# Adjacency-sum operands, split order and store placement in a three-layer graph kernel

## The edit

Seven edits. The buffers T and S/x1 swap places in SBUF, so that x1 and S start at 64 modulo 128 bytes and T at 0. The store of a graph's y is issued by the DMA queue's program one turn later, behind the next graph's loads. One 128x64 matmul of zeros goes ahead of m1. Of the seven products m5 and m3 change places, so m5 is last. p3 loops over the halves of the nodes outside and the features inside. The split of S3 moves from the first norm to the next step, behind the sums S2 and S4, and the other splits of S and the sum c11 move ahead of x3. In the second norm VectorE does the sums and moments of all four tiles with only the first two y, and the last two y come behind the split of h; ScalarE interleaves the last two splits of T with it.

```diff
--- before.py
+++ after.py
@@ -54,17 +54,17 @@
         w_both = sb("w_both", [P, 4, KF, 2, F], F32R)
         w_hi, w_lo = w_both[:, :, :, 0, :], w_both[:, :, :, 1, :]
         adj_hi, adj_lo = pair("adj", [P, RING, T, N])
-        x1_hi, x1_lo = pair("x1", [P, T, F])
         s2_hi, s2_lo = pair("s2", [P, T, F])
 
-        S_hi, S_lo = pair("S", [P, 4, 2, P])
+        T_hi, T_lo = pair("T", [P, 4, 2, N // 2])
 
 
         inv_rows = sb("inv_rows", [P, T], F32)
         std1 = sb("std1", [P, T], F32)
 
         xT_hi, xT_lo = pair("xT", [P, T, F])
-        T_hi, T_lo = pair("T", [P, 4, 2, N // 2])
+        x1_hi, x1_lo = pair("x1", [P, T, F])
+        S_hi, S_lo = pair("S", [P, 4, 2, P])
 
         x2_hi, x2_lo = pair("x2", [P, KF, N])
         x3_hi, x3_lo = x2_hi, x2_lo
@@ -289,16 +289,15 @@
                     sp.wait_ge(adj_tile_split[1][k], 1)
 
             load(2, third_adj_free, third_rows_free)
-            sp.wait_ge(y_ready, T)
-            sp.dma_start(out[0], v2[:, :, :]).then_inc(stored, DMA)
             with sp.Fori(3, NB) as i:
                 load(i, lambda half: sp.wait_ge(T_ready, (i - 2) * 4),
                      lambda: sp.wait_ge(rows_ready, i * T))
 
-                sp.wait_ge(y_ready, (i - 1) * T)
-                sp.dma_start(out[i - 2], v2[:, :, :]).then_inc(stored, DMA)
-            sp.wait_ge(y_ready, (NB - 1) * T)
-            sp.dma_start(out[NB - 2], v2[:, :, :]).then_inc(stored, DMA)
+                sp.wait_ge(y_ready, (i - 2) * T)
+                sp.dma_start(out[i - 3], v2[:, :, :]).then_inc(stored, DMA)
+            for b in (NB - 3, NB - 2):
+                sp.wait_ge(y_ready, (b + 1) * T)
+                sp.dma_start(out[b], v2[:, :, :]).then_inc(stored, DMA)
 
             for j in range(T):
                 sp.wait_ge(y_ready, (NB - 1) * T + j + 1)
@@ -444,6 +443,7 @@
                     return three_passes(pe, acc, st[1], mv[1], False, True)
 
                 pe.wait_ge(x1_split, at(new, T, 2))
+                pe.matmul(bank_b[T - 1][:, N - 64:N], zeros[:, 0:P], zeros[:, 0:64], start=True, stop=True)
                 product(m1, x1_block(0, low), adj_block(low, left)).then_inc(m1_done, 1)
                 pe.wait_ge(x1_split, at(new, T, T))
                 product(m2, x1_block(0, high), adj_block(high, left)).then_inc(m2_done, 1)
@@ -451,29 +451,31 @@
                 pe.wait_ge(S_split, at(new, 4, 1 - 8))
                 product(m7, S_block(S3), T_block(T3))
                 product(m4, x1_block(1, high), T_block(T4))
+                pe.wait_ge(S_split, at(new, 4, 2 - 8))
+                product(m6, S_block(S2), T_block(T2)).then_inc(m6_done, 1)
                 pe.wait_ge(S_split, at(new, 4, 3 - 8))
-                product(m6, S_block(S2), T_block(T2)).then_inc(m6_done, 1)
-                product(m5, S_block(S1), T_block(T1)).then_inc(m5_done, 1)
-                pe.wait_ge(S_split, at(new, 4, 4 - 8))
                 pe.wait_ge(c11_added, at(new, 1, -1))
                 product(m3, S_block(S4), adj_block(high, right)).then_inc(m3_done, 1)
+                pe.wait_ge(S_split, at(new, 4, 4 - 8))
+                product(m5, S_block(S1), T_block(T1)).then_inc(m5_done, 1)
 
             def p3(new, by_seven=False):
 
                 g_hi, g_lo = g_of(new)
 
                 order = (1, 0) if by_seven else (0, 1)
-                for f in range(KF):
-                    cols = slice(f * P, (f + 1) * P)
-
-                    for side in (slice(0, N // 2), slice(N // 2, N)):
-                        for n, k in enumerate(order):
-                            if f == 0:
-                                pe.wait_ge(g_split, at(new, KF, n + 1))
+
+                for side in (left, right):
+                    for n, k in enumerate(order):
+                        if side is left:
+                            pe.wait_ge(g_split, at(new, KF, n + 1))
+                        for f in range(KF):
+                            cols = slice(f * P, (f + 1) * P)
                             mm = three_passes(pe, bank_x2(new)[f][:, side],
                                               (w_hi[:, 1, k, cols], w_lo[:, 1, k, cols]),
                                               (g_hi[:, k, side], g_lo[:, k, side]), n == 0, n == KF - 1)
-                    mm.then_inc(p3_done, 1)
+                            if side is right and n == KF - 1:
+                                mm.then_inc(p3_done, 1)
 
             def p4(old):
 
@@ -733,25 +735,23 @@
             def x3_in_place(f):
                 relu_in_place(f, bank_a[f], b2_col, x3_hi_ready)
 
-            def norm2(old, tiles=range(T), nxt=None):
+            def norm2(old, tiles=range(T)):
 
                 for j in tiles:
                     act.wait_ge(moments2_ready, at(old, T, j + 1))
                     act.activation(std2[:, j:j + 1], moments2[:, j, 1:2], ACT.Sqrt,
                                    bias=eps_col[:, :]).then_inc(std2_ready, 1)
-                    if nxt is not None and j < T - 1:
-                        row_sum(nxt, j)
 
             def step(new, last=False, ahead=True, by_seven=True):
                 old, nxt = before(new), before(new, -1)
                 x3(old, 0)
                 if by_seven:
                     split_S(new, S1)
+                    split_S(new, S2)
+                    split_S(new, S4)
                 x3_in_place(0)
                 if by_seven:
-                    split_S(new, S2)
                     copy_m1(new)
-                    split_S(new, S4)
                 x3(old, 1)
                 x3_in_place(1)
                 if by_seven:
@@ -769,9 +769,14 @@
                 x2(new, 0)
                 x2(new, 1)
                 if not last:
-                    for i in range(4):
-                        split_T(nxt, i)
-                    norm2(old, nxt=nxt)
+                    split_T(nxt, 0)
+                    split_T(nxt, 1)
+                    for j in range(T):
+                        norm2(old, range(j, j + 1))
+                        if j < T - 1:
+                            row_sum(nxt, j)
+                        if j < 2:
+                            split_T(nxt, 2 + j)
                     h(nxt)
                     row_sum(nxt, T - 1)
                     s2(new)
@@ -992,7 +997,6 @@
                         sum_S(new, S3)
                     if j == T + 1:
                         sum_S(new, S1)
-                        split_S(new, S3)
                     if a == 0:
 
                         dve.wait_ge(rows_ready, at(new, T, T))
@@ -1040,48 +1044,79 @@
                 dve.wait_ge(x3_hi_ready, at(old, KF, f + 1))
                 sub_hi(x3_lo[:, f, :], bank_a[f][:, :], x3_hi[:, f, :]).then_inc(x3_split, 1)
 
+            def sum_v2(old, a, banks=bank_b):
+                if a == 0:
+
+                    dve.wait_ge(x1b_ready, at(old, T, T))
+                    if old is not LAST:
+
+                        dve.wait_ge(stored, at(old, DMA, DMA))
+                dve.wait_ge(p7_done, at(old, T, a + 1))
+                dve.tensor_tensor(v2_of(old)[:, a, :], banks[a][:, 0:F], x1b[:, slot(old), a, :],
+                                  ALU.add).then_inc(v2_ready, 1)
+
+            def stats_2(old, a):
+                dve.wait_ge(v2_ready, at(old, T, a + 1))
+                dve.bn_stats(stats2[:, a, :], v2_of(old)[:, a, :]).then_inc(stats2_ready, 1)
+
+            def moments_2(old, a):
+
+                dve.wait_ge(eps_set, 1)
+                dve.wait_ge(stats2_ready, at(old, T, a + 1))
+                dve.bn_aggr(moments2[:, a, :], stats2[:, a, :]).then_inc(moments2_ready, 1)
+
+            def rstd_2(old, b):
+                dve.wait_ge(std2_ready, at(old, T, b + 1))
+                dve.reciprocal(rstd2[:, b:b + 1], std2[:, b:b + 1]).then_inc(rstd2_ready, 1)
+
+            def y(old, b):
+                dve.wait_ge(rstd2_ready, at(old, T, b + 1))
+                dve.tensor_scalar(v2_of(old)[:, b, :], v2_of(old)[:, b, :], moments2[:, b, 0:1], rstd2[:, b:b + 1],
+                                  ALU.subtract, ALU.mult).then_inc(y_ready, 1)
+
             def norm2(old, turns=range(T + 1), banks=bank_b):
 
                 for j in turns:
                     a, b = j, j - 1
-                    if a == 0:
-
-                        dve.wait_ge(x1b_ready, at(old, T, T))
-                        if old is not LAST:
-
-                            dve.wait_ge(stored, at(old, DMA, DMA))
                     if a < T:
-                        dve.wait_ge(p7_done, at(old, T, a + 1))
-                        dve.tensor_tensor(v2_of(old)[:, a, :], banks[a][:, 0:F], x1b[:, slot(old), a, :],
-                                          ALU.add).then_inc(v2_ready, 1)
+                        sum_v2(old, a, banks)
                     if b >= 0:
-                        dve.wait_ge(std2_ready, at(old, T, b + 1))
-                        dve.reciprocal(rstd2[:, b:b + 1], std2[:, b:b + 1]).then_inc(rstd2_ready, 1)
+                        rstd_2(old, b)
```

(40 more changed lines are left out.)

## The program it belongs to

```python
# L0
h = x @ W0 + b0
v = (adj @ h) / adj.sum(-1, keepdims=True)
x1 = layernorm(x + v)                       # over the 256 features
# L1: three graph layers
x2 = relu(adj @ (x1 @ W1) + b1)
x3 = relu(adj @ (x2 @ W2) + b2)
out = adj @ (x3 @ W3) + b3
y = layernorm(x1 + out)
```

## Baseline

| what | value |
|---|---|
| median of 3 runs | 573.67 us (573.2 to 574.07) |
| the profiled execution's own time, and its span | 572.1 us, 570.3 us |
| TensorE matmul busy | 542.2 us, 95% of the span, 4081 matmuls |
| VectorE / ScalarE / GpSimd busy | 450.0 us (79%) / 355.7 us (62%) / 351.9 us (62%) |
| granted TensorE clock, mean | 0.994 |
| mean of a 128x256 matmul of p4 (x2 by W2), 100 to 540 us | 277 ns |
| mean of a 128x256 matmul of p6 (x3 by W3), same stretch | 281 ns |
| mean of a 128x256 matmul of m2 (x1 by adj), lo and hi passes | 281 ns |
| VectorE waiting on ScalarE's in-place relu, 100 to 540 us | 17.2 us in 30 waits |
| ScalarE waiting on the DMA of adj, 100 to 540 us | 11.5 us in 12 waits |

### Its profile

The page is one execution under the profiler, slowest core; times in us unless marked ns, Lnnn a source line. Parts: engine busy times, 40 slices in busy tenths (PEclk is TensorE's granted clock), DMA queues, the critical chain, the costliest instruction groups (busy, mean ns, idle before and its releaser), DMA issues.

```text
span 570.3 us, 12001 instructions
## 1 busy us (share of the span) xinstructions
PE 542.2 (95%) x4081; PEld 516.0 (90%) x4081; DVE 450.0 (79%) x1271; ACT 355.7 (62%) x916; POOL 351.9 (62%) x337
## 2 busy tenths in 40 slices
PE   8999699999999999988999999799999999999896
PEld 7899699999998999988999999799999989899896
DVE  5875988888878888767887887678888887888847
ACT  5766357485675847748477574675748567574542
POOL 3749409669293884928849295492966929388100
PEclk9999799999999999999999999999999999999999
DMA  8430070512507033070330705106051150700001
GB/s 331 168 112 1 8 252 1 199 62 56 202 2 259 1 106 155 2 259 0 104 154 1 257 0 195 64 1 257 0 200 58 53 206 1 258 2 38 1 2 74
DMA packets 14589, 58.47 MB, mean 103 GB/s; under 512 B 1744, under 2 KB 2256, under 8 KB 12752
## 3 DMA queue, kind: packets, MB, share of 16 engines
q1 hardware_dynamic: 13824, 55.58, 26.6%
q10 hardware_dynamic: 720, 2.36, 1.1%
HBM read 49.55 MB, written 8.39 MB: 102 GB/s over the span
## 4 chain that ended last, share of the span: by engine, by line
DVE 27%; PE 24%; issue 15%; ACT 13%; POOL 11%; DMA 9%; SPq 1%; DVEq 0%; POOLq 0%; ACTq 0%
DMA adj_raw<-in_adjT 9%; POOL w_raw L1235 6%; PE bank_a L204 5%; POOL adj_lo L1217 5%; PE bank_a L206 5%; PE bank_a L205 5%; ACT T_hi L577 3%; PE bank_b L204 3%; PE bank_b L205 3%; PE bank_b L206 3%; DVE h_lo L848 3%; DVE v L1065 3%; DVE stats L1062 3%; DVE x L1015 3%; ACT std L740 2%
## 5 line engine op out<-in xcount | busy, mean ns | idle before, releaser
L1217 POOL TENSOR_TENSOR adj_lo<-adj_raw,adj_hi 128x512 fp32r<-128x512 f32 x56 | 70.8, 1296 | 161.5 <-DVE S_lo L848 153.4
L204 PE MATMUL bank_b<-h_hi,adj_hi 128*128 128x256 f32 (+1 forms) x256 | 73.2, 286 | 5.6 <-DVE h_lo L848 5.6
L1247 POOL TENSOR_TENSOR T_lo<-w_raw,T_hi 128x512 fp32r<-128x512 f32 x56 | 71.8, 1313 | 0.0
L205 PE MATMUL bank_b<-h_lo,adj_hi 128*128 128x256 f32 (+1 forms) x256 | 71.5, 279 | 0.0
L206 PE MATMUL bank_b<-h_hi,adj_lo 128*128 128x256 f32 (+1 forms) x256 | 71.5, 279 | 0.0
L647 ACT ACTIVATE std<-moments,eps_col 128x1 f32<-128x1 f32 x64 | 18.8, 293 | 82.0 <-DVE moments L1028 78.9
L848 DVE TENSOR_TENSOR x_lo<-bank_a,x_hi 128x512 fp32r<-128x512 f32 x62 | 42.8, 690 | 30.2 <-ACT bank_a L714 29.6
L204 PE MATMUL bank_b<-s_hi,adj_hi 128*128 128x256 f32 x232 | 64.9, 280 | 0.0
L206 PE MATMUL bank_b<-s_hi,adj_lo 128*128 128x256 f32 x232 | 64.7, 279 | 0.0
L205 PE MATMUL bank_b<-s_lo,adj_hi 128*128 128x256 f32 x232 | 64.7, 279 | 0.0
L1065 DVE TENSOR_SCALAR v<-v,moments,rstd 128x256 f32<-128x256 f32 x64 | 58.4, 912 | 0.6
(11 more groups left out here) (190 smaller groups left out, 2078.8 us busy)
## 6 DMA issues: line engine op xcount, KB each, us to landing
adj_raw<-in_adjT SPq DMA_DIRECT2D x29, 512.0 KB, 5.7
adj_rows<-in_adj SPq DMA_DIRECT2D x14, 1024.0 KB, 9.4
xT_raw<-in_xT SPq DMA_DIRECT2D x15, 512.0 KB, 6.6
out_y<-v SPq DMA_DIRECT2D x15, 512.0 KB, 2.9
x_raw<-in_x SPq DMA_DIRECT2D x14, 512.0 KB, 7.4
w_raw<-in_w SPq DMA_DIRECT2D x1, 768.0 KB, 13.7
adj_raw<-in_adjT ACTq DMA_DIRECT2D x1, 512.0 KB, 6.1
x_raw<-in_x ACTq DMA_DIRECT2D x1, 512.0 KB, 8.0
```

The lines of the kernel that those rows point to most:

```text
L204: pe.matmul(acc, st[0], mv[0], start=start, stop=False)
L205: pe.matmul(acc, st[0], mv[1], start=False, stop=False)
L1217: pool.tensor_tensor(adj_lo[:, s, k, :], adj_raw[:, k, :], adj_hi[:, s, k, :].bitcast(F32), ALU.subtract).then_inc(adj_split, 1)
L1247: pool.tensor_tensor(T_lo[:, i, :, :], T_raw[:, i, :, :], T_hi[:, i, :, :].bitcast(F32), ALU.subtract).then_inc(T_split, 1)
```

## Measured

Slower: a run takes 7.5% more time than it did.

The changed kernel takes 619.09 us (median of 10 runs, 610.78 to 626.47) against 573.78 us (572.01 to 574.75): slower by 45.3 us, ratio 1.075, interval 1.0705 to 1.0796. The profiled execution took 620.0 us, its span is 618.2 us.

The account below looks back on a forecast made before the run. The prediction took TensorE, busy for 542 of 570 us, to bound the kernel. Its terms, 8 + 2.5 + 0.7 - 1.2 - 2, gave +8 us, shaded to +6, so 579.5 us, range 568 to 588.

Parts of the forecast that it names:

- p3's order: At p3, both feature blocks end together, so ScalarE's four relus start late and the second norm about 0.8 us later.
- The order of the second norm: In the second norm, one y moved behind h gives h about 0.5 us; the first norm's chain ends about 0.8 us later.
- The S3 split holding m7: At the seven products, S3's split behind S2 and S4 delays m7; at loop turns about 2.5 us more.
- The layout, the store and the zeros: New places of x1 and S gain 1.2 us, earlier adj loads perhaps 2 us; the zeros cost 0.7 us.

## Afterwards

### Why the prediction was wrong: the side was right, half of the loss was not in it

The measured 619.1 us has two main causes of about equal size, and the prediction of 579.5 us (568 to 588) had only the second, at less than half its size. In what follows, y is the instruction that normalizes a tile in the second norm, and v2 is the sum that it works on. The numbers on single instructions are from one profiled execution of each kernel.

- **The main cause, which the prediction put at nothing: y stands still behind GpSimd.** y waits while GpSimd works. In the kernel before, the first y of every ordinary step starts 1.2 us ahead of GpSimd's 128x256 sums, on a 128x512 subtraction, and is over just after that ends (1.4 us in all). The new order of the S splits lets GpSimd's run of work start 2.6 us instead of 1.5 us ahead of TensorE's p6, so the same y starts on the 128x256 sums, and in some steps it does not end until GpSimd has run out of work: 9.85, 8.30 and 7.93 us, where 0.4 us is enough with GpSimd idle. TensorE then idles for 6.6 to 8.3 us at its next product, and its granted clock halves. With two waits added so that GpSimd pauses, and nothing else changed, the kernel took 595.7 us: 23.4 us of the 45.3 us. With the order of S and of the seven products alone put back, no such y was left after the first step in the profiled execution, and the kernel took 594.5 us (589.4 to 600.6); with that order alone in the kernel before it took 592.6 us (587.3 to 602.8), with two y of 8.1 and 8.2 us. The later start of the second norm, from p3's order, pushes the same way: with p3's order alone put back one long y was left and the kernel took 605.6 us.
- **The order of the second norm: the right place, a term too small.** The prediction said that taking one y out ahead of the split of h gives h 0.5 us, and that the first norm, and with it x1's split, comes late because the second norm starts late and that y comes back behind h: about 0.6 us a step, 8 us in all. The late start is not needed for the loss, and h gained nothing: the norm's order alone, in the kernel before, costs 1.3 us a step, 17 us in all (592.2 us against 575.0 us). VectorE took 13.3 to 13.5 us instead of 12.1 to 12.3 us from the second norm's first sum to the first norm; the split of h ended 0.2 us later after that sum, not 0.5 us sooner, and the work behind it took 3.65 us instead of 2.6 us, with two y of 0.69 and 1.21 us where one of 0.97 us stood. TensorE's wait for x1's split went from 4.5 to 15.3 us, while its wait for h only turned into an equal one for v2. In the changed kernel an ordinary step is 1.7 us longer.
- **p3's order: x2's relus came late as said, but the long steps don't hang on it.** The prediction let the whole chain begin with x2's relus and so the second norm 0.8 us late. That came out: the second norm started 2.9 us instead of 2.1 us after p7's first matmul, and TensorE waited 0.2 to 1.0 us at p0 for v2. But with p3's order put back the ordinary steps stayed at 35.6 to 35.8 us: the wait only moved on to x1's split. The 13.5 us that this run saved (605.6 us) went with two of the three long y.
- **The S3 split holding m7: right.** In most ordinary steps TensorE waits about 0.25 us for S, where it waited only at the turns of the loop; the order of S alone lengthens an ordinary step by 0.4 us. At the two turns the prediction had 2.5 us more in all. With the order of S alone the steps with a turn took 39.4 and 40.6 us instead of 37.3 and 37.6 us, 5.1 us more in all or 4.3 us over the ordinary lengthening, and the granted clock was 0.50 for a while in both, so this term was somewhat small.
- **The layout, the store and the zeros: not isolated.** The matmuls that read adj with x1 or S took 280 to 283 ns in the kernel before and, at the full clock, 277 to 280 ns in the changed one. At 3 to 4 ns on 18 matmuls a step and 1 to 2 ns on the other 24 that would be an estimated 0.1 us a step, the size that the prediction gave it. ScalarE's waits for the DMA of adj (11.5 us) went to none, as was said, but what that is worth was not measured, and the zeros' matmul had no run of its own either.
- **What could have been read before.** The kernel before has one y of 7.54 us, in its first step, with TensorE waiting 5.3 us for v2 and its clock at half; and the mean of that group was 912 ns where the same operation in the first norm takes 415 ns. The prediction took these as fixed durations, where they are waits for GpSimd that depend on when y starts.

It stays open why a y that starts on the 128x256 sums is let in at once in one step and not in the next: in the changed kernel, starts 0.02, 0.17 and 0.60 us into a sum were over within 1.01 us, while starts 0.05, 0.23 and 0.60 us into one were not.

### What to carry to other kernels

A VectorE instruction whose duration in the trace varies between a few fixed values, as y did between 0.40, 0.61, 0.97 and 1.40 us in the kernel before, may be waiting for another engine, and then a reordering that shifts one of the two against the other reprices it; look at its maximum, not only its mean. Where VectorE and GpSimd get in each other's way, give GpSimd's stream a pause at the point where VectorE's instruction must get in, and keep TensorE's supply from hanging on it. An off-path instruction that is moved to give one chain room (y out from ahead of h) goes ahead of another chain: here TensorE's wait for h was up to 0.4 us a step, and the one for x1's split that it opened was 1.2 to 1.5 us.

### What the hardware showed that was not expected

- **One engine can be kept out through many instructions of the other.** Over the profiles of the changed kernel, the one before and six variants, 204 of the y started while GpSimd ran a 128x512 subtraction, and none took over 1.6 us. 193 started on its 128x256 sums, and 16 of these took 6.3 to 10 us and ended 0.15 us after GpSimd had run out of work. The Trainium skill, "SBUF — State Buffer", section "Who interferes with whom", says that tensor_scalar, y's kind of instruction, can work in a mode that needs the port pair shared with GpSimd, an exclusive lock, and that issue order decides who blocks until the other's instruction is finished. The traces agree that y ends just behind the end of a GpSimd instruction (251.55 us against 251.40 us). They differ in that this need not be the first to end: it was the eleventh here, and the measurement decides.
- **The clock stays at half after a stall of 8 us.** Within the 9.85 us y the granted clock fell to 0.50 (1.2 GHz), and it was still 0.50 at 254 to 256 us, over 2 us after TensorE had resumed at 252.03 us; the w-by-x passes took 0.41 us instead of 0.28 us. The Trainium skill, "TensorE: Matmul & The Clock Gate", section "What's actually happening", tells of these two levels and of a drop after idling; the trace agrees. Even so the loss stayed near the stall itself: TensorE's stalls of 8.3, 6.9 and 6.6 us came with steps 7.6, 7.1 and 5.4 us longer than the like steps without, as the usual waits for S and for x1's split were missing behind the second and the third.
- **The order of another engine's work can change how long a matmul takes.** The passes of x3 by W3 took 281 ns in the kernel before and with the norm's order alone, and 277 ns with the order of S alone, at the same addresses in all three. So the 4 ns that tell p6 from p4 are not their operands' places; what they are was not looked into.
